# A longer ring of row blocks in the mixing stage, and the score bias as one wide product

**Profiler page.** How to read it: one execution, slowest core, us unless ns; L and a number is a source line. 1 busy time by engine, 2 the same in 40 slices (tenths; PEclk the granted TensorE clock), 3 DMA queues, 4 the chain that set the end, 5 groups by cost and what they waited for, 6 DMA issues and landing times. The chain is left out here.

```text
span 629.2 us, 16344 instructions
## 1 busy us (share of the span) xinstructions
PE 583.4 (93%) x5308; PEld 307.9 (49%) x5308; DVE 523.6 (83%) x1029; ACT 450.7 (72%) x937; POOL 447.5 (71%) x458
## 2 busy tenths in 40 slices
PE   7999999999999999999768998999859899999994
PEld 4323333333333333332335664666438788888883
DVE  3589999999999999999756996999889688888983
ACT  3887777777777778775448886888657577777771
POOL 5857988899889889955771264666777566666666
PEclk9999999999999999999979998999979899999998
DMA  7432333332223333000019394110132222222210
GB/s 270 158 138 114 135 134 135 135 134 95 81 96 134 134 135 134 20 2 15 1 42 227 74 214 78 48 39 34 45 88 81 64 71 71 65 65 67 71 46 2
DMA packets 49596, 58.12 MB, mean 92 GB/s; under 512 B 31932, under 2 KB 44836, under 8 KB 47544
## 3 DMA queue, kind: packets, MB, share of 16 engines
q1 hardware_dynamic: 44120, 49.23, 26.2%
q0 software_dynamic: 5120, 6.99, 3.5%
q10 hardware_dynamic: 288, 1.05, 0.4%
HBM read 50.19 MB, written 10.28 MB: 96 GB/s over the span
## 5 line engine op out<-in xcount | busy, mean ns | idle before, releaser
L831 PE MATMUL s_proj<-x_px,w_kv 64*64 64x512 f32 x256 | 130.9, 603 | 0.4 <-DVE qk L607 0.3
L837 PE MATMUL s_proj<-x_px,w_kv 64*64 64x512 f32 x256 | 130.9, 604 | 0.0
L2159 POOL DMA_INDIRECT out<-orow,m_rows x96 | 94.3, 982 | 50.2 <-issue 30.3
L1264 POOL DMA_INDIRECT rows_by_group<-r_pay,r_slot_i x64 | 66.1, 1033 | 46.5 <-DVE r_slot_i L1593 8.5
L501 POOL TENSOR_TENSOR half_px<-x_px 128x1024 f32<-128x1024 f32 x30 | 71.4, 2379 | 30.6 <-DMA x_px<-in_x 30.6
L522 POOL TENSOR_TENSOR pre<-va 128x1024 f32<-128x1024 f32 x32 | 76.2, 2381 | 21.0 <-DVE va L623 19.1
L607 DVE TENSOR_TENSOR qk<-s_proj,q 128x512 f32<-128x512 f32 x128 | 85.3, 677 | 5.1 <-PE s_proj L837 2.8
L623 DVE TENSOR_TENSOR va<-b_a,v_sb 128x1024 f32<-128x1024 f32 x62 | 75.6, 1219 | 6.4 <-PE b_a L875 6.4
L317 ACT ACTIVATE x_sq<-x_px 128x1024 f32<-128x1024 f32 x64 | 67.2, 1049 | 18.6 <-PE b_x L912 18.6
L2132 PE MATMUL s_delta<-m_xsT,m_w_cur 128*64 128x128 f32 x1152 | 72.3, 275 | 0.0
L836 PE MATMUL s_ln<-x_px,w_kv 64*64 64x512 f32 x128 | 67.7, 609 | 0.0
(11 more groups left out here) (319 smaller groups left out, 1748.0 us busy)
## 6 DMA issues: line engine op xcount, KB each, us to landing
x_px<-in_x SPq DMA_DIRECT2D x15, 2048.0 KB, 7.8
m_rows<-rows_by_group SPq DMA_DIRECT2D x96, 72.0 KB, 1.9
wt<-in_w2T SPq DMA_DIRECT2D x8, 512.0 KB
rows_by_group<-rows_by_group SPq DMA_DIRECT2D x1, 2286.0 KB, 9.8
out<-orow,m_rows POOLq DMA_INDIRECT x96, 2.3
x_px<-in_x ACTq DMA_DIRECT2D x2, 512.0 KB, 5.9
x_px<-in_x SPq DMA_DIRECT2D x2, 512.0 KB, 7.2
rows_by_group<-r_pay,r_slot_i POOLq DMA_INDIRECT x64
```

The lines of the kernel that those rows point to most:

```text
L831: mm(b_k[i][LO, :], w_kv[LO, 0, :], px(t, j, LO), start=True, stop=True)
L837: mm(b_k[i][HI, :], w_kv[HI, 0, :], px(t, j, HI), start=True, stop=True).then_inc(done["kv_product"], 1)
L1264: g.indirect_dma_start(rows_d, bass.IndirectOffsetOnAxis(ap=slot_i[:, c % 2, k:k + 1], axis=0), pay[:, c % 2, k, :], None).then_inc(scatte ...
L2159: nc.gpsimd.indirect_dma_start(out_d, bass.IndirectOffsetOnAxis(ap=rows[:, i, ID0:ID0 + 1].bitcast(I32), axis=0), orow[:, i, :], None, bou ...
```

**Timings so far.**

| what | value |
|---|---|
| median of three runs | 631.02 us (630.22 to 632.86) |
| the profiled execution | 631.13 us, span 629.2 us |
| busy share: TensorE, VectorE, ScalarE, GpSimd | 93%, 83%, 72%, 71% |
| score, bias matmuls on the chain (L1818), each two | 0.11 us |
| score, main matmuls on the chain (L1816), each four | 0.63 to 0.70 us |
| output scatters (L2159) | 96, 982 ns each, landing after 2.3 us (median) |
| TensorE busy from 490 to 494 us | 1.15 of 4.00 us |
| TensorE busy from 570 to 590 us | 20.00 of 20.00 us |

**Computes.**

```python
h = _L0_tok_ref(x, ..., 4, 8)
h = h + _L0_attn_ref(_layernorm(h, axis=-1), ...)
h = h + _L0_ffn_ref(_layernorm(h, axis=-1), ...)

# _L0_ffn_ref
for _ in range(DEPTH + 1):                      # DEPTH = 7
    score = jnp.einsum('td,td->t', flat_x, w1s[current]) + b1s[current]
    all_logits.append(score)
    choice = ((jnp.sign(score) + 1.0) / 2.0).astype(jnp.int32)
    current = current * 2 + choice + 1
path_weights = jax.nn.gelu(jnp.abs(logits), approximate=False)
for i in range(DEPTH + 1):
    t_i = jnp.einsum('td,tdo->to', flat_x, w2s[nodes_i]) + b2s[nodes_i]
    out = out + t_i * path_weights[:, i][:, None]
```

**Patch.** The bias product of `score` is issued as one 512-wide product for each half, ahead of the wait for the normalised tokens. The ring has 24 buffers in place of 16 (and 12 pairs of path weights in place of 8), the loops that turn over it have 12 steps in place of 8, and the semaphores count pairs. Blocks 16 to 23 are loaded behind the late table without waiting for a scatter; GpSimd waits for the landing of the first 16 scatters ahead of block 16. The last twelve pairs are scattered without being held back, in place of the last four.

```diff
--- before.py
+++ after.py
@@ -1805,17 +1805,18 @@
             if not live(c):
                 return
             i = 2 * c + k
-            pe.wait_ge(norm3, i + 1)
             if i > 0:
                 pe.wait_ge(logits_kept, 2 * i)
             else:
                 pe.wait_ge(parts, 5)
                 pe.wait_ge(consts, CONST_ROUTE)
+            for b in range(2):
+                mm(b_g[:, b, :].rearrange("p (f n) -> p f n", f=2), one[half(b), :], b1_sum[half(b), :].rearrange("p (o n) -> p o n", o=1).broadcast_to([C, 2, 256]),
+                   start=True, stop=False)
+            pe.wait_ge(norm3, i + 1)
             for f in range(2):
                 for b in range(2):
-                    mm(b_g[:, b, 256 * f:256 * f + 256], xn3[half(b), i % 2, P * f:P * f + P], w1[half(b), :], start=True, stop=False)
-                for b in range(2):
-                    j = mm(b_g[:, b, 256 * f:256 * f + 256], one[half(b), :], b1_sum[half(b), :], start=False, stop=True)
+                    j = mm(b_g[:, b, 256 * f:256 * f + 256], xn3[half(b), i % 2, P * f:P * f + P], w1[half(b), :], start=False, stop=f == 1)
             j.then_inc(logits, 1)
 
         def ranks(c):
@@ -1918,7 +1919,7 @@
     def sem(name):
         return ctx.enter_context(nc.semaphore(name))
 
-    ROWS, RING, SPLITS = 16, 4, 4
+    ROWS, RING, SPLITS = 24, 4, 4
     PAIRS, TURN = NBLK // 2, ROWS // 2
     TURNS, PEELED = NBLK // ROWS, 2
     HALF = UNITS // 4
@@ -1946,8 +1947,8 @@
 
     scaled, turned, x_kept, parts_kept, split, spreads, w_kept, mixed, mixed_kept, back, back_kept, weighed = (sem("m_" + n) for n in
         "scaled turned x_kept parts_kept split spreads w_kept mixed mixed_kept back back_kept weighed".split())
-    rows_in = [sem(f"m_rows_in{i}") for i in range(ROWS)]
-    written = [sem(f"m_written{i}") for i in range(ROWS)]
+    rows_in = [sem(f"m_rows_in{i}") for i in range(TURN)]
+    written = [sem(f"m_written{i}") for i in range(TURN)]
 
     def due(n):
 
@@ -1972,17 +1973,19 @@
         def load(k, i):
             b = ROWS * k + i
             if due(b - ROWS + 1):
-                sp.wait_ge(written[i], 16 * k)
+                sp.wait_ge(written[i // 2], 32 * k)
             r = sp.value_load(row0[0:1, b:b + 1] if isinstance(b, int) else row0[0:1, bass.ds(b, 1)], min_val=0, max_val=SPARE * BLK)
-            sp.dma_start(rows[:, i, :], rows_d[bass.ds(r, BLK), :]).then_inc(rows_in[i], 16)
+            sp.dma_start(rows[:, i, :], rows_d[bass.ds(r, BLK), :]).then_inc(rows_in[i // 2], 16)
         sp.wait_ge(tables_ready, 2)
         for q in range(2):
             sp.wait_ge(scattered[q], 16 * QC * EARLY_CHUNKS // 2)
-        for i in range(ROWS):
+        for i in range(EARLY):
             load(0, i)
         sp.wait_ge(tables_ready, 4)
         for q in range(2):
             sp.wait_ge(scattered[q], 8 * NT)
+        for i in range(EARLY, ROWS):
+            load(0, i)
         with sp.Fori(1, TURNS) as k:
             for i in range(ROWS):
                 load(k, i)
@@ -2020,8 +2023,7 @@
                 v.wait_ge(back, m - 2)
                 q = k if j >= 3 else k - 1
                 if due(q):
-                    v.wait_ge(written[i], 16 * q)
-                    v.wait_ge(written[i + 1], 16 * q)
+                    v.wait_ge(written[i // 2], 32 * q)
                 d.tensor_tensor(orow[:, i:i + 2, :], rb[:, 0:P].rearrange("p (b c) -> p b c", b=2), rows[:, i:i + 2, H0:H0 + C], ALU.add).then_inc(back_kept, 1)
             if there(m - 2):
 
@@ -2053,8 +2055,7 @@
 
                 n = (j + 1) % TURN
                 q = k if j + 1 < TURN else k + 1
-                for i in (2 * n, 2 * n + 1):
-                    act.wait_ge(rows_in[i], 16 * (q + 1))
+                act.wait_ge(rows_in[n], 32 * (q + 1))
                 if due(m + 1 - TURN):
                     act.wait_ge(turned, m + 2 - TURN)
                 a.activation(path_w[:, n, PATHS].rearrange("p (b u) -> p b u", b=2), rows[:, 2 * n:2 * n + 2, P0:P0 + UNITS], ACT.Gelu).then_inc(weighed, 1)
@@ -2148,18 +2149,22 @@
 
         for b in range(NBLK):
             i = b % ROWS
-            pool.wait_ge(rows_in[i], 16 * (b // ROWS + 1))
+            if b == EARLY:
+
+                for n in range(EARLY // 2):
+                    pool.wait_ge(written[n], 32)
+            pool.wait_ge(rows_in[i // 2], 32 * (b // ROWS + 1))
             pool.wait_ge(back_kept, b // 2 + 1)
-            if b // 2 + 4 < PAIRS:
+            if b // 2 + 12 < PAIRS:
                 if b % 2 == 0:
                     pool.wait_ge(turned, b // 2 + 5)
                 else:
                     pool.wait_ge(mixed, b // 2 + 3)
 
             nc.gpsimd.indirect_dma_start(out_d, bass.IndirectOffsetOnAxis(ap=rows[:, i, ID0:ID0 + 1].bitcast(I32), axis=0), orow[:, i, :], None,
-                                         bounds_check=TOKENS - 1, oob_is_err=False).then_inc(written[i], 16)
-        for i in range(ROWS):
-            pool.wait_ge(written[i], 16 * TURNS)
+                                         bounds_check=TOKENS - 1, oob_is_err=False).then_inc(written[i // 2], 16)
+        for i in range(TURN):
+            pool.wait_ge(written[i], 32 * TURNS)
 
 
 def program(nc, A, out):
@@ -2175,7 +2180,7 @@
         gid, row0 = (top.enter_context(nc.sbuf_tensor(n, [1, P], I32)) for n in ("gid", "row0"))
         ident = top.enter_context(nc.sbuf_tensor("ident", [P, P], F32))
         mixing = [top.enter_context(nc.sbuf_tensor("m_" + n, shape, dt)) for n, shape, dt in
-                  (("select", [P, UNITS, C], BF16), ("ident_b", [P, P], BF16), ("path_w", [P, 8, PATH_COLS], F32))]
+                  (("select", [P, UNITS, C], BF16), ("ident_b", [P, P], BF16), ("path_w", [P, 12, PATH_COLS], F32))]
         with ExitStack() as ctx:
             block, routed = scan_and_route(nc, ctx, banks, A, h1, avg, cen, f, wt, gid, row0, ident, mixing, rows_d)
             mix_blocks(nc, ctx, block, routed, wt, gid, row0, ident, mixing, rows_d, out)
```

**Predicted.** The prediction took TensorE to bound the mixing stage, a step every 2.91 us. Its terms, 4.3 + 2.7 + 3.3 + 1.2 = 11.5 us, took 631.0 to 619.5 us, range 615.5 to 625.5.

**After the run.** New time over old: 0.984, so faster.

The changed kernel took 623.00 us (median of four runs, 617.13 to 623.79), the kernel before 631.94 us (630.22 to 633.14). The ratio is 0.984, with a 95% interval from 0.980 to 0.988. The profiled execution took 622.77 us with a span of 621.0 us, against 631.13 and 629.2 before. A second set of runs of the same kernel gave 620.59 us and a ratio of 0.982 (0.976 to 0.989).

The account below looks back on a forecast made before the run.

Parts of the forecast that it names:

- the later stalls: Mixing, steps 9 to 47: 114.43 us against 110.6 due; most small stalls hang on the same ring, 2.7 us saved.
- the tail: After the last output addition: with twelve unpaced pairs only the last pair's two scatters follow, not four, saving 3.3 us.
- the bias: Scan scores: two pairs of 0.11 us per score leave the path behind the normalisation, saving 1.2 us over sixteen.
- The first stall: Mixing, steps 5 to 9: block 16's load waits for the first scatter; 4.7 us lost, 4.3 us counted as saved.
- GpSimd's wait before block 16: GpSimd waits once for sixteen landings before block 16, about 2.5 us, which the longer ring should hide.
- The way to a slower end: Unpaced scatters and longer code cost 0.4 us a step in last twelve steps and loops: near 635 us; slower, chance 0.03.

**Why the prediction was right, and where its terms were off.**

The forecast was 619.5 us (615.5 to 625.5), 11.5 us faster; 623.0 us was measured, 8.9 us faster. The main cause of the gain is shown. A block's rows could be loaded only after the scatter of the block 16 before it had landed, and that round (scatter, load, ScalarE) ended too late for a TensorE that starts a step every 2.91 us. With 24 buffers it ends in time. With nothing of the change altered but the distance, so that the loads waited for both scatters of the pair 16 blocks before, the kernel took 635.04 us, a ratio of 1.007 to the kernel before (1.003 to 1.011). With each load waiting only for the scatter of its own block, for which the stores got one semaphore a block again, it took 631.32 us (0.998, 0.995 to 1.001). With a distance of 20 blocks it took 621.64 us in the same set of runs, and the changed kernel, with 24, took 620.59 us in another set.

That the sum came near is in part luck: the later stalls gave 1.2 us more than forecast, the tail 2.0 us less and the bias somewhat less. A step below runs from one pair's transposes to the next pair's.

- **The first stall (4.3 us forecast, from a load that waits for the first scatter).** Right in this pair of traces: steps 5 to 9 went from 16.34 to 12.02 us, 4.32 us. Part of it was the clock: before, TensorE was busy 1.15 of 4 us from 490 to 494 us, then ran at a granted clock of 0.57, and one step's 28 products took 3.07 us in place of 1.68. After the change the clock was 1.00 there. How much this stall costs differs between executions, though: with the distance of 16 blocks put back, steps 5 to 9 took only 13.14 us (waiting by pairs) and 14.51 us (by own scatter), with the clock at 1.00 from 490 to 498 us. Steps 0 to 9 together took 32.90 us before, in one trace, 30.83 and 31.07 us in those two, and 28.61 to 30.59 us in five traces with 20 or 24 blocks. So the size of 4.3 us rests on one pair of traces.
- **The later stalls (2.7 us forecast, most of the small stalls of the 38 steps from step 9).** Too low: 3.88 us. All of them went, not most; the steps now take 110.71 us, the pace to a tenth of a microsecond, against 114.59 before. (The forecast's 114.43 us subtracts a start in the chain of waits, 498.74, from one in the timeline; in the timeline alone it is 114.59.) With the distance of 16 put back, the 38 steps took 116.80 us.
- **The tail (3.3 us forecast).** This is the term that was most mis-sized: it is worth 1.29 us. The forecast said that, without pacing over the last twelve pairs, GpSimd would catch up and only the last pair's two scatters would follow the last output addition. (Three scatters fewer at 1.29 us would be 3.9 us, and 3.0 if the first starts 0.85 us after the addition; how it came to 3.3 is not said.) GpSimd did catch up: from pair 41 to pair 45 a pair's first scatter starts 0.85 us after its addition. But behind step 47 nothing is left to transpose and the steps get shorter, so pair 46's addition starts only 1.01 us after pair 45's and pair 47's 2.41 us later, while a pair costs GpSimd 2.58 us. Four scatters start after the last addition, in place of the two that were forecast and the five that start with the pacing back up to the last four pairs (7.70 us from last addition to end with it, 6.42 without). What is left of the tail is set by GpSimd's rate: from pair 41 on its lag no longer shrinks, so more unpaced pairs would not shorten it.
- **The bias (1.2 us forecast, over sixteen scores).** Somewhat too high: 0.6 to 1.1 us reach the mixing, by a comparison of single stretches of the scan, since the times with and without it overlap (620.59 and 622.69 us). The last score did get 0.21 us shorter, the two pairs of 0.11 us that the forecast takes off. The last three halves gained 0.3 us and the way from there to the first step of the mixing 0.2 to 0.5. But five halves in the middle gained only 0.1 to 0.2 us (42.23 and 42.13 us with the old product, 42.00 to 42.05 with the new), and four early ones gained 0.4 us just ahead of a wait for a scatter that varies by more than that; whether it outlasts the wait is not shown. I had spread the gain over sixteen scores without asking which wait ends last in each part.
- **GpSimd's wait before block 16 (about 2.5 us, hidden).** Right in the changed kernel: GpSimd's gap there was 2.60 us, no step of TensorE from step 9 on took over 2.92 us, and GpSimd was back at its pace seven pairs later.
- **The way to a slower end** (unpaced scatters and longer code slow the engines) did not happen: the last eleven steps take 32.05 us, 2.91 each, with and without pacing, and all 38 steps in the loops of twelve keep the pace of 2.91 us that the kernel before had in its undisturbed stretches.

The profiled pair differs by 8.2 us, the medians by 8.9. The first profile of the changed kernel entered the scan 1.2 us later than the kernel before (333.04 us against 331.84), in code that the change leaves alone; a second profile of the same code entered it at 331.73 us. That 1.2 us belongs to chance, not to a term of the sum.

One rule of the Trainium skill bears on the round. DMA: Bandwidth & Descriptors, section "Anatomy of one DMA — SWDGE (gpsimd) path", puts a fixed cost of about 2.0 us on a DMA from GpSimd, most of it the receipt of the write from the target memory. The trace agrees in size: the 96 scatters landed after a median of 2.3 us in both kernels; how that splits no run here shows.

**What to carry to other kernels.**

When a buffer is loaded again only after its own store has landed, write down the whole round (store issued, landed, load issued, landed, first reader) and compare it with the steps the ring leaves; a short ring shows as a few small gaps on the bounding engine and a chain that runs through store and load. Semaphores shared by two transfers make the first wait for the second. In this kernel's 38 steps that cost 4.8 us with the loads 16 blocks behind (121.62 us against 116.80) and nothing that can be seen with 20 or 24 (110.71 us, the pace), so lengthen the ring before you merge them. And size a drain by the rate of the engine that drains and by when the last items really arrive, since the last steps of a pipeline can be shorter than the others, as they are here.

**What the runs showed that I had not expected.**

- The steps are repeatable to a hundredth: five traces with 20 or 24 blocks of distance all give 110.71 us for the same 38 steps. Parts of a microsecond can be read from traces whose total times differ by 3.8 us.
- What differs between executions lies ahead of them: the entry into the scan (331.39 to 333.07 us in eight traces), the interval of the scan in which a wait for early scatters ends (11.1 to 14.3 us), and steps 0 to 5 of the mixing (16.5 to 18.9 us), where the granted clock stands at 0.50 for a shorter or a longer time after TensorE had little to do (in the second trace of the changed kernel TensorE was busy 1.32 of 4 us from 462 to 466 us, and the clock was 0.50 from 464 to 472 us). With the loads held 20 blocks behind, where these steps took 18.94 us, the clock was still 0.57 from 474 to 478 us, where the first trace of the changed kernel had 1.00.
- With the loads 16 blocks behind again and the rest of the change in place, the kernel took 635.04 us when they waited by pairs and 631.32 us when each waited for its own scatter (with one semaphore a block for the stores); beside them the kernel before took 631.92 and 632.33 us. Without the longer ring, the rest of the change is a loss or nothing.
